# A decoder layer on 8 cores, two per batch: equal roles against two different programs

## The edit

The constants of the roles become attributes of a class `Share`, of which there are two. `EARLIER` scans 3 quarters (768 tokens), does cross attention on 6 tiles in two halves of 3, and owns tiles 0 to 5. `LATER` scans all 4 quarters, does cross attention on 8 tiles, and owns tiles 6 and 7 only, in the second half; its first half has keys and values but no queries (units S0 and S1 and join M0 are gone). Each has a plan of its own, and both programs are built in one launch, behind a branch on the core's number. The copies that select a role's own tiles (`take_own`, `take_queries`) go. The mixture's jobs of `EARLIER` have 384 columns: 4 experts for the first half, 4 for both halves as two jobs with one load of the weights, and 4 for the second half. `LATER` has 8 jobs of 256 columns. The output tensor grows to 6 tiles per core.

```diff
-ORDER = [("CS".index(at[0]), 2 * int(at[1]) + r) for at in ORDER_OF.split() for r in range(2)]
...
-SOLO = 6
-
-JOBS = [(e, 0, OW) for e in range(SOLO)] + [(e, 0, 2 * OW) for e in range(SOLO, E)] + [
-    (e, OW, OW) for e in range(SOLO)]
-
-STEP = [(j, range(f, f + BANK // w)) for j, (_, _, w) in enumerate(JOBS) for f in range(0, KF, BANK // w)]
...
+class Share:
+
+    def __init__(self, name, quarters, tiles, own, order, joins, solo):
+        self.name, self.quarters, self.tiles, self.solo = name, quarters, tiles, solo
+        self.scanned_tiles = quarters * QTT
+        self.start = tuple(sum(tiles[:h]) for h in range(CH))
+        self.own = tuple(last - first for first, last in own)
+        self.own_start = tuple(first for first, _ in own)
+        self.at = tuple(sum(self.own[:h]) for h in range(CH))
+        self.owned = sum(self.own)
+        self.halves = [h for h in range(CH) if self.own[h]]
+        self.started = (slice(0, QTT), slice(QTT, self.scanned_tiles))
+        self.blocks = {CROSS: [(0, SB), (SB, SB)], SELF: [(n * P, P) for n in range(sum(tiles))]}
+        self.order = [("CS".index(at[0]), 2 * int(at[1]) + pair) for at in order.split() for pair in range(2)]
+        self.joins = [("CSM".index(at[0]), int(at[1])) for at in joins.split()]
+        self.norms = {join: sum(2 if s == SELF else 1 for s, _ in self.joins[:i]) for i, join in enumerate(self.joins)}
+        self.split_order = [(CROSS, 0, 0)] + [
+            (s, which, h) for s, h in self.joins if s != MIX
+            for which in ((1,) if s == CROSS else (0, 1) if self.own[h] else (0,))]
+        self.plan_jobs()
...
+    def plan_jobs(self):
+        columns = [(self.at[h] * P, self.own[h] * P) for h in self.halves]
+        if len(columns) == 1:
+            loads = [[(e, *columns[0])] for e in range(E)]
+        else:
+            loads = [[(e, *columns[0])] for e in range(self.solo)]
+            loads += [[(e, *part) for part in columns] for e in range(self.solo, E)]
+            loads += [[(e, *columns[1])] for e in range(self.solo)]
+        self.jobs = [job for load in loads for job in load]
+        self.load_of = [i for i, load in enumerate(loads) for _ in load]
+        self.experts = [load[0][0] for load in loads]
+        self.step = [(j, range(f, f + BANK // w)) for j, (_, _, w) in enumerate(self.jobs)
+                     for f in range(0, KF, BANK // w)]
+        self.steps = len(self.step)
+        self.starts = [min(n for n, (i, _) in enumerate(self.step) if i == j)
+                       for j in range(len(self.jobs))] + [self.steps]
+        self.load_steps = [[n for n, (j, _) in enumerate(self.step) if self.load_of[j] == i]
+                           for i in range(len(loads))]
...
+    def count(self, s, h):
+        return self.own[h] if s == SELF else self.tiles[h]
+    def wide(self, s, h):
+        return self.count(s, h) * P
+    def width(self, h):
+        return self.tiles[h] * P
...
+    def row_heads(self, s, h):
+        return min(2 * BANK // self.wide(s, h), HG)
+    def projections(self, s, h):
+        return -(-self.count(s, h) * D // BANK)
+    def split_width(self, s, which, h):
+        return S if (s, which) == (CROSS, 0) else self.wide(SELF if (s, which) == (SELF, 1) else CROSS, h)
+    def scans_of(self, h):
+        return range(self.start[h] // QTT, -(-(self.start[h] + self.tiles[h]) // QTT))
...
+    def first_query(self, s, h, i):
+        return max(i - self.own_start[h], 0) * P if s == SELF else 0
+    def on_diagonal(self, s, h, i):
+        return s == SELF and i >= self.own_start[h]
+    def blocks_of(self, s, h):
+        return range(len(self.blocks[s])) if s == CROSS else range(self.own_start[h] + self.own[h])
...
+EARLIER = Share("early_", 3, (3, 3), ((0, 3), (3, 6)), "C0 C1 C2 C3 S0 S1 S2 S3", "C0 C1 S0 S1 M0 M1", 4)
+LATER = Share("late_", 4, (4, 4), ((0, 0), (6, 8)), "C0 C1 C2 C3 S2 S3", "C0 C1 S0 S1 M1", 0)
...
     def mamba(self):
         def earlies():
-            for q in range(1, NQ):
+            for q in range(1, self.share.quarters):
                 yield 0.0, lambda: 0.0 if ("m_A", q - 1) in self.uses and (
...
-                use, u = uses["second", s, n, i, j0], unit(s, n) % 3
-                k0, ksz = BLOCKS[s][i]
-                a, diag = first_query(s, n // G, i), on_diagonal(s, n // G, i)
+                use, w = uses["second", s, n, i, j0], wide(s, n)
+                k0, ksz = share.blocks[s][i]
+                a, diag = share.first_query(s, n // G, i), share.on_diagonal(s, n // G, i)
                 pe.wait_ge(ones_in, 16)
-                for rows_of in range(0, HG, ROW_HEADS[s]):
+                for rows_of in range(0, HG, row_heads(s, n)):
                     wait_evicted(pe, "neg_rows", s, n, rows_of)
                 wait_free(pe, use)
-                for j in range(j0, j0 + BANK // WIDE[s]):
-                    base = (j - j0) * WIDE[s]
-                    m = nc.tensor.matmul(banks(use)[0:ksz, base + a:base + WIDE[s]], keys(s, n, j, k0, k0 + ksz)[0:STACKED],
-                                         queries(u, s, slice(0, STACKED))[:, j, a:WIDE[s]], start=True, stop=not diag)
+                for j in range(j0, j0 + BANK // w):
+                    base = (j - j0) * w
+                    m = nc.tensor.matmul(banks(use)[0:ksz, base + a:base + w], keys(s, n, j, k0, k0 + ksz)[0:STACKED],
+                                         queries(s, n, slice(0, STACKED))[:, j, a:w], start=True, stop=not diag)
                     if diag:
                         m = nc.tensor.matmul(banks(use)[0:ksz, base + a:base + a + P], ident_bf[:],
-                                             masks_T_bf[:, i % ROLES, :], start=False, stop=True)
+                                             masks_T_bf[:], start=False, stop=True)
...
-            def take_own(dst, src):
-
-                return nc.vector.copy_predicated(dst, role[:].bitcast(I32).to_broadcast(list(dst.shape)), src)
-
-
             def s_norm3(h):
-                for t in range(OT):
-                    mine, tile = h * OT + t, h * HT + ROLES * t
-                    own.step(normed(A[:, mine, :], X[:, tile, :], mv, ROLES * t, sc[:, 0, :]))
-                    own.step(normed(A_odd[:, t, :], X[:, tile + 1, :], mv, ROLES * t + 1, sc[:, 0, :]))
-                    own.step(nc.vector.tensor_copy(Xo[:, mine, :], X[:, tile, :]))
-                own.settle()
-                for t in range(OT):
-                    mine, tile = h * OT + t, h * HT + ROLES * t
-                    own.step(take_own(A[:, mine, :], A_odd[:, t, :]))
-                    own.step(take_own(Xo[:, mine, :], X[:, tile + 1, :]))
+                for t in range(share.own_start[h], share.own_start[h] + share.own[h]):
+                    own.step(normed(A[:, share.at[h] + t - share.own_start[h], :], X[:, t, :], mv, t - share.start[h],
+                                    sc[:, 0, :]))
...
-            def take_queries(h):
-                wait_evicted(dve, "s_turn", h)
-                for k in range(KD):
-                    for t in range(OT):
-                        own.step(nc.vector.tensor_copy(xq[:, k, t * P:(t + 1) * P], xT[:, k, ROLES * t * P:(ROLES * t + 1) * P]))
-                own.settle()
-                for k in range(KD):
-                    for t in range(OT):
-                        m = take_own(xq[:, k, t * P:(t + 1) * P], xT[:, k, (ROLES * t + 1) * P:(ROLES * t + 2) * P])
-                m.then_inc(xq_made, 1)
...
                 _, c0, w = JOBS[job]
-                use = uses["up", n]
-                pe.wait_ge(lo_made, piece_index(job, 3) + 1)
-                pe.wait_ge(h2_lo, KD * (1 if c0 + w <= OW else 2))
+                use, load = uses["up", n], share.load_of[job]
+                pe.wait_ge(lo_made, piece_index(load, 3) + 1)
+                pe.wait_ge(h2_lo, KD * (share.mixed(share.half_of_job(job)) + 1))
                 wait_free(pe, use)
                 for i, f in enumerate(fs):
                     for k in range(KD):
                         for a, bb in PARTS:
-                            m = nc.tensor.matmul(banks(use)[:, i * w:(i + 1) * w], w1[:, job % 2, k, a, f * P:(f + 1) * P],
+                            m = nc.tensor.matmul(banks(use)[:, i * w:(i + 1) * w], w1[:, load % 2, k, a, f * P:(f + 1) * P],
                                                  h2[:, k, bb, c0:c0 + w], start=(k == 0 and (a, bb) == (0, 0)),
                                                  stop=(k == KD - 1 and (a, bb) == PARTS[-1]))
...
-                            m = nc.tensor.matmul(banks(use)[:, k * w:(k + 1) * w], w2[:, job % W2S, f, a, k * P:(k + 1) * P],
+                            m = nc.tensor.matmul(banks(use)[:, k * stride:k * stride + w], w2[:, load % W2S, f, a, k * P:(k + 1) * P],
                                                  mid[:, n % (LAG + 1), bb, i * w:(i + 1) * w],
...
-_OUT_SHAPE = (OWN * P, D)
+_OUT_SHAPE = (max(EARLIER.owned, LATER.owned) * P, D)
...
```

(82 more changed lines are left out.)

631 lines of the change are left out of this document (333 added, 298 removed).

## The computation

```python
x = x + scan_layer(layernorm(x))        # in/gate projections to 512, liquid scan over all 1024 tokens
    # h = a_t * a_base * h + b_t * x_t ;  y_t = sum_n h * c_t     (state of 16, along the tokens)
x = x + cross_attention(layernorm(x), ctx)   # 16 heads of 16, 154 keys, no mask
x = x + block(layernorm(x))
    # a   = causal self attention(ln(x)) + x, 16 heads of 16
    # moe = sum_e w_e * (gelu(ln(a) @ w1[e] + b1) @ w2[e] + b2), 8 experts, 256 -> 1024 -> 256
    # w   = softmax of the two largest router logits, zero for the others
    #       (every expert is computed for every token)
    # block = moe + a
```

## Where the time went without the edit

| what | value |
|---|---|
| time, median of 3 runs | 667.66 us (657.92 to 671.39) |
| profiled execution: its time, its span | 665.8 us, 664.3 us (core 1, the slowest) |
| spans of cores 0 to 7 | 655.4, 664.3, 660.2, 655.1, 664.2, 654.3, 645.4, 652.9 us |
| mean granted TensorE clock of cores 0 to 7 | 0.887, 0.885, 0.878, 0.887, 0.877, 0.889, 0.918, 0.917 |
| busy, core 1 | TensorE 586.8 us (88%), its weight load 444.2, VectorE 456.9 (69%), ScalarE 294.0 (44%), GpSimd 206.6 (31%) |
| chain that ended last, by engine | TensorE 62%, VectorE 14%, ScalarE 8%, DMA 3%, issue 2% |

### Its profile

How to read it: one execution, slowest core, us unless ns; L and a number is a source line. 1 busy time by engine, 2 the same in 40 slices (tenths; PEclk the granted TensorE clock), 3 DMA queues, 4 the chain that set the end, 5 groups by cost and what they waited for, 6 DMA issues and landing times.

```text
span 664.3 us, 10097 instructions; the slowest of 8 cores (645.4 to 664.3 us)
## 1 busy us (share of the span) xinstructions
PE 586.8 (88%) x3855; PEld 444.2 (67%) x3855; DVE 456.9 (69%) x925; ACT 294.0 (44%) x541; POOL 206.6 (31%) x170
## 2 busy tenths in 40 slices
PE   6988789797959997898869987989899879999997
PEld 1767679686648443443535654648689868899996
DVE  5696877789676656799888858448266845665655
ACT  1331131130101456666126462775975544456661
POOL 1442041041310103310200000134457734468890
PEclk9898898886755676799979997989999879999999
DMA  7402000000230025220603222332347422448560
GB/s 193 130 7 55 0 2 1 0 1 1 71 79 1 1 72 141 58 71 2 178 24 95 51 60 59 97 101 93 107 136 168 159 79 80 142 133 193 182 192 16
DMA packets 45838, 53.68 MB, mean 81 GB/s; under 512 B 9097, under 2 KB 34652, under 8 KB 45788
## 3 DMA queue, kind: packets, MB, share of 16 engines
q1 hardware_dynamic: 45791, 53.05, 29.0%
HBM read 48.32 MB, written 4.71 MB: 80 GB/s over the span
## 4 chain that ended last, share of the span: by engine, by line
PE 62%; DVE 14%; ACT 8%; DMA 3%; issue 2%; DVEq 0%; SPq 0%; ACTq 0%
PE PS L1619 12%; PE PS L1603 12%; PE PS L1511 5%; PE PS L1198 4%; PE PS L1489 4%; PE PS L1206 3%; PE PS L1458 3%; ACT pt L1766 3%; PE PS L1360 3%; DVE mx L2162 3%; DMA w_in<-in_L_ffn_e_w 3%; PE PS L1345 3%; PE PS L1474 2%; PE PS L1319 2%; PE PS L1349 2%
## 5 line engine op out<-in xcount | busy, mean ns | idle before, releaser
L2477 POOL TENSOR_TENSOR w<-w_in,w 128x512 fp32r<-128x512 f32 x112 | 143.1, 1304 | 153.5 <-ACT w L1794 153.4
L1603 PE MATMUL PS<-h,w 128*128 128x256 f32 (+1 forms) x672 | 105.0, 305 | 1.2 <-ACT pt L1766 1.1
L1619 PE MATMUL PS<-mid,w 128*128 128x256 f32 (+1 forms) x672 | 103.7, 303 | 2.5 <-ACT pt L1766 1.8
L2354 DVE CAST mid<-PS 128x512 fp32r<-128x512 f32 x64 | 44.2, 690 | 87.9 <-ACT PS L1805 87.3
L1603 PEld LDWEIGHTS PS<-h,w 128*128 128x128 f32 x672 | 92.6, 195 | 6.9 <-ACT pt L1766 1.3
L1619 PEld LDWEIGHTS PS<-mid,w 128*128 128x128 f32 x672 | 92.1, 194 | 7.6 <-ACT pt L1766 2.1
L1766 ACT ACTIVATE pt<-PS 77x512 f32<-77x512 f32 (+2 forms) x160 | 79.1, 557 | 30.4 <-PE PS L1492 15.6
L2162 DVE TENSOR_REDUCE mx<-PS 128x2 f32<-128x308 f32 (+4 forms) x120 | 75.6, 677 | 23.1 <-PE PS L1458 14.7
L1794 ACT CAST w<-w_in 128x512 fp32r<-128x512 f32 x112 | 67.0, 621 | 28.7 <-DMA w_in<-in_L_ffn_e_w 27.7
L1805 ACT ACTIVATE PS<-PS,eb 128x256 f32<-128x256 f32 (+1 forms) x112 | 49.6, 475 | 59.2 <-PE PS L1603 58.9
L1489 PE MATMUL PS<-qs,keys 99*128 99x256 bf16 (+2 forms) x256 | 57.6, 310 | 6.4 <-ACT qs L1754 2.3
(11 more groups left out here) (261 smaller groups left out, 962.6 us busy)
## 6 DMA issues: line engine op xcount, KB each, us to landing
w_in<-in_L_ffn_e_w SPq DMA_DIRECT2D x112, 256.0 KB, 3.9
keys<-k_store SPq DMA_DIRECT2D x12, 192.0 KB, 3.5
xq_store<-parts SPq DMA_DIRECT2D x4, 384.0 KB, 2.8
qs<-xq_store SPq DMA_DIRECT2D x8, 192.0 KB, 3.5
k_store<-parts SPq DMA_DIRECT2D x4, 384.0 KB, 2.7
keys<-k_store SPq DMA_DIRECT2D x12, 128.0 KB, 3.4
shares<-w_store SPq DMA_DIRECT2D x12, 128.0 KB, 5.1
w_mamba<-in_L_attn_in_proj_w SPq DMA_DIRECT2D x1, 1024.0 KB, 10.5
```

Source lines behind the costliest of these rows:

```text
L1603: m = nc.tensor.matmul(banks(use)[:, i * w:(i + 1) * w], w1[:, job % 2, k, a, f * P:(f + 1) * P], h2[:, k, bb, c0:c0 + w], start=(k == 0 a ...
L1619: m = nc.tensor.matmul(banks(use)[:, k * w:(k + 1) * w], w2[:, job % W2S, f, a, k * P:(k + 1) * P], mid[:, n % (LAG + 1), bb, i * w:(i + 1 ...
L2354: middle.step(nc.vector.tensor_copy(hi, gelu))
L2477: nc.gpsimd.tensor_tensor(piece_to(job, i, 1), piece_from(job, i), piece_to(job, i, 0).bitcast(F32), ALU.subtract).then_inc(lo_made, 1)
```

## Timing with the edit

Slower: a run takes 15.4% more time than it did.

| what | before | after |
|---|---|---|
| time, median | 669.52 us (657.92 to 695.12, 4 runs) | 764.28 us (761.99 to 769.25, 4 runs) |
| ratio after / before | | 1.154, 95% interval 1.136 to 1.172 |
| profiled execution: time, span of the slowest core | 665.8, 664.3 us | 761.99, 758.0 us |
| spans of the even cores | 655.4, 660.2, 664.2, 645.4 us | 758.0, 757.9, 758.0, 755.7 us |
| spans of the odd cores | 664.3, 655.1, 654.3, 652.9 us | 549.1, 560.5, 559.7, 556.8 us |

The kernel became 15% slower.

The account below looks back on a forecast made before the run. The slowest core sets the time, its chain of waits mostly through TensorE; for even cores 668 - 43 (scan) - 20 (cross attention) - 6 (selection, projections) - 7 (weights) + 84 (mixture) + 6 (narrower instructions, branch) = 682 us, range 662 to 703.

Parts of the forecast that it names:

- This term: Mixture of experts on even cores, 6 tiles instead of 4: 266 us of matmuls after 182, so 84 us more.
- even cores lose one scan stage of four: Scan on even cores: a stage costs 40 to 53 us in the chain of waits; 43 us taken off.
- Cross attention at 20 us: Cross attention on even cores, 6 tiles instead of 8: 20 us saved, as narrower instructions keep their fixed parts.
- selection: Selection of own tiles and a part of the key and value projections go on even cores: 6 us saved.
- self attention stays about the same: Self attention on even cores: about unchanged, with 21 tile-by-block products for 20.
- 7 for fewer weight loads: Expert weights on even cores loaded and split 12 times, not 14, relieving the waits on them: 7 us saved.
- The strongest way to the other side: Case for not slower: the scan stage is worth 53 us and cross attention gives its full 27, making 665 us.

## Looking back

### Why the prediction was wrong

The direction was right, slower, but 682 us was forecast, with a range of 662 to 703, and 764 us was measured. The forecast was 14 us more than before; it became 95. In the spans of the slowest cores the miss is 80 us: 22 had been lost by the end of cross attention (41 us gained there, 63 forecast), 34 in self attention and 24 behind it. So three steps failed, and with any one of them put right the sum would still have missed by over 40 us.

**The main cause of the slowdown is the mixture of experts on the even cores: 6 tiles instead of 4, at a TensorE that was already full.** With only 4 of the 6 tiles put through the mixture, and all else as changed, the kernel took 673.5 us instead of 764.3, level with the kernel before (672.8 on the same chip). Behind self attention TensorE was busy for 50 of 50 us at a granted clock of 1.00, so each added matmul lengthened the time. This term was forecast at 84 us, 256 groups of six matmuls at 1.04 us, and the trace has these groups at 1.04 us. The Trainium skill, page "TensorE: Matmul & The Clock Gate", on back-to-back matmuls in its part 1, says that they start, at the full clock, N / 2.4 GHz plus some 2.5 ns apart; for 384 columns that is, as an estimate from this page, 163 ns. The trace has 1.04 us for six, 173 ns for one, which is 10 ns more, and the trace decides.

**The first step that failed is "even cores lose one scan stage of four", 43 us off the end.** The scan did end 47.5 us earlier. But putting the fourth quarter back on the even cores cost 2.6 us (766.9 against 764.3; up to 8 us if the difference between the two chips is taken out). The chain of waits of before ran through all four quarters, and so it seemed that each was worth its length. Beside it ran a second chain that was nearly as long: the first half of cross attention needs only the first two quarters. Its tokens are transposed at 152.9 us before and at 148.9 after, then come projections, the store, 13 us of issuing the loads of keys and queries (169.8 to 182.9 us after, 176.6 to 189.3 before), maxima and rows. None of that waits for the last quarter. Before, the quarter ran on top of this chain and ended 4 us before the first exponential; after, the first exponential came 35 us behind the scan's end. It moved from 224.65 to 208.85 us, by 15.8 us.

**Cross attention at 20 us was nearly right as a size.** From its first exponential to its last output projection it took 102.5 us before and 77.0 after: 25 us less, with exponentials at 491 ns instead of 597. Together with the 15.8 us it ended 41 us earlier, where scan, cross attention and selection had been put at 63 to 69.

**The second step that failed is "self attention stays about the same".** It took 34 us longer. The new layout of the keys puts the second half's first keys over the first half's last unit, so that load went out 21 us later than it could have, and at the seam between the halves attention's pipeline ran dry. With the keys laid over units that are long done, self attention on core 4 took 174 us, as before. That core's span fell by 29 us, as some 8 us of the mixture moved behind self attention, and the time by 18 us, as another core, at a lower granted clock, was then the slowest. The prediction had counted products (21 for 20), which was right, and had not followed when a buffer comes free.

**The third step that failed is the end: the last stretch, behind self attention, grew by 101 us, not by 77 (84 for the mixture less 7 for fewer weight loads).** 84 are the matmuls. Some 15 more come from the mixture having got less far when self attention ended: 326 matmuls of 256 columns before (39 us of work), 140 of 384 after (24 us). Why less of it fitted in was not settled. The second PSUM bank of the mixture's accumulator, which 384 columns need, is not the main reason: with 4 of the 6 tiles in the mixture, so 256 columns and one bank, it was 25 us of work too. The 7 us for fewer weight loads did not show: in both kernels the last stretch holds 21 to 22 us beside the mixture's matmuls.

Two suspicions fell. The branch and the second program cost nothing that can be seen: with the even cores' program alone on all cores, the cores of the die at the usual clock took 752.6 to 760.9 us, as with the branch. And ScalarE's order at the start of cross attention (it rounds weights before it takes the rows) is worth 7 us there, which were lost again further on: with the weights moved, 769.7 us.

The strongest way to the other side was put at 665 us, by a dearer scan quarter. It went the other way: a quarter was worth 3 to 8 us. The forecast of 682 us lay 21 us under the upper end of its range, and the 35 to 40 us missing from this quarter alone are more than that; so are the 34 us of self attention.

### What to carry to other kernels

When work goes, ask what will end last without it: the chain of waits shows the one that won, not the one a few microseconds behind it, and a stage that overlaps with the filling of the next is worth only its lead over that filling. When a buffer layout changes, list for each load which earlier use frees its room; equal counts of products do not tell it. And when work is moved between cores, the core that receives it pays in full if its engine is saturated: here two tiles of the mixture cost 91 us, and the savings elsewhere, with the key room mended, came to 13.

### What the runs showed of the hardware

With all 8 cores on the even cores' program, one die was granted less clock in the dense stretch than the other, at the same code and nearly the same load. Core 3 first, then core 5 (stretch, busy us of each engine, granted clock, DMA share, GB/s):

```profile
600.00:650.00 50.00, 50.00 (x261) 50.00 (x260) 29.67 (x56) 18.12 (x33) 13.20 (x12) 0.84 0.29 65
...
700.00:750.00 50.00, 50.00 (x255) 50.00 (x255) 29.37 (x55) 23.45 (x43) 26.97 (x21) 0.81 0.50 124
```

```profile
600.00:650.00 50.00, 50.00 (x289) 49.69 (x288) 32.21 (x61) 19.81 (x36) 15.46 (x12) 1.00 0.24 77
```

At 0.84 TensorE completed 261 matmuls in 50 us, at 1.00 it was 289. The Trainium skill, page "TensorE: Matmul & The Clock Gate", part 1 on the clock gate, says that a die goes to 13/16 of the clock once three of its cores run dense matmuls, while one or two never cause it. The 0.84 to 0.87 of cores 0 to 3, all busy for 50 of 50 us in each stretch from 550 to 700 us, and the 0.81 of core 3 behind it, roughly agree with that; the 1.00 of cores 4 to 7 in the same time, all four as dense, does not, nor do the rows of the kernel before, where every core was granted 1.00 from 550 to 600 us with TensorE busy for 50 of 50 us. With only the keys laid elsewhere, all of cores 0 to 3 were busy for 50 of 50 us from 500 to 550 us and were granted 0.84 or 0.85. From 550 us, with the odd cores of that die done by 557, cores 0 and 2 were as busy as before and had 1.00. Core 1 in the first of these stretches:

```profile
500.00:550.00 50.00, 50.00 (x383) 50.00 (x383) 28.45 (x49) 26.67 (x57) 32.77 (x26) 0.84 0.45 131
```

On the other die of that run cores 4, 5 and 6 were busy for 50 of 50 us in the same stretch, core 7 for 42.6, and the first three had 1.00. So a die with three or four dense cores was granted less clock in some cases and not in others, and what decides it was not found. In the changed kernel, where the odd cores are done by 561 us, the even cores had 1.00 from 550 to 700 us.
